# The loop over batches 1 to 5 of a language model's towers, written out

### Which function is being tuned?

```python
h = embed[hash(x)] @ proj_w.T * scale                 # (8, 1024, 256)
xn = layernorm(h)
q, k, v = heads(xn)                                   # rotary features in half of q and k
att = softmax(where(causal, q @ k.T / 4, -inf))
h = h + (att @ v).reshape(b, t, 256) @ Wc
x2 = layernorm(h)
h = h + experts(x2) + shared(x2)                      # top 2 of 8, capacity 2560
```

### Which lines change?

The loop statement for the hardware becomes a loop that runs while the program is built. Batches 1 to 5 stand in the program one behind the other, `b` is an integer in each, and with it every value that is waited on and every address that depends on the batch is a constant. The helper `alone` then adds no increments. Work, tiles and order on each engine stay the same.

```diff
             batch(0, 2)
-            with eng.Fori(1, B - 2) as b:
+            for b in range(1, B - 2):
                 batch(b, 2)
             batch(B - 2, 1)
             batch(B - 1, 0)
```

### What does the profiler show before the change?

How to read it: one execution, slowest core, us unless ns; L and a number is a source line. 1 busy time by engine, 2 the same in 40 slices (tenths; PEclk the granted TensorE clock), 3 DMA queues, 4 the chain that set the end, 5 groups by cost and what they waited for, 6 DMA issues and landing times. The chain is left out here.

```text
span 2412.9 us, 41819 instructions
## 1 busy us (share of the span) xinstructions
PE 2071.9 (86%) x13253; PEld 1335.4 (55%) x13253; DVE 1513.6 (63%) x2905; ACT 1057.6 (44%) x1556; POOL 648.8 (27%) x959
## 2 busy tenths in 40 slices
PE   4598998998998998998998999759977998999890
PEld 4444364463454454454454443448766887888680
DVE  3587778777777777777778785372213454544463
ACT  1305646646646646646646556421113343433110
POOL 2103213213113113113112211126670100000776
PEclk9769999999999999999999999879988999999995
DMA  3425414514514514514414522135654243332786
GB/s 108 107 43 127 106 56 108 136 56 109 133 58 109 129 58 113 128 57 115 127 56 110 119 66 76 64 128 195 223 185 153 96 139 123 112 105 79 245 245 198
DMA packets 185408, 283.44 MB, mean 117 GB/s; under 512 B 22940, under 2 KB 152604, under 8 KB 178972
## 3 DMA queue, kind: packets, MB, share of 16 engines
q1 hardware_dynamic: 170876, 245.30, 36.5%
q0 software_dynamic: 14336, 35.67, 4.7%
HBM read 145.79 MB, written 135.00 MB: 116 GB/s over the span
## 5 line engine op out<-in xcount | busy, mean ns | idle before, releaser
L1033 DVE TENSOR_REDUCE mx<-sm 128x1 f32<-128x512 f32 (+3 forms) x1216 | 744.4, 656 | 133.2 <-PE sm L619 130.6
L840 ACT ACTIVATE prob<-st 128x1024 f32<-128x1024 f32 (+3 forms) x768 | 594.9, 812 | 345.1 <-PE st L665 338.6
L619 PE MATMUL sm<-ka,qa 96*128 96x128 bf16 (+3 forms) x2304 | 445.3, 286 | 51.6 <-DVE mx L1033 26.8
L665 PE MATMUL st<-qa,ka 99*128 99x512 bf16 (+3 forms) x1536 | 388.2, 336 | 40.2 <-ACT prob L840 16.0
L916 POOL TENSOR_SCALAR_AFFINE_SELECT prob<-prob 128x256 f32<-128x256 f32 x512 | 207.8, 407 | 796.3 <-ACT prob L840 791.6
L619 PEld LDWEIGHTS sm<-ka,qa 96*128 96x128 bf16 x2304 | 191.6, 100 | 354.5 <-DVE mx L1033 224.9
L680 PE MATMUL pv<-prob,v 128*32 128x512 f32 (+3 forms) x3072 | 329.4, 501 | 1.5 <-POOL prob L916 0.8
L665 PEld LDWEIGHTS st<-qa,ka 99*128 99x128 bf16 x1536 | 132.0, 99 | 194.9 <-ACT prob L840 81.0
L1492 POOL DMA_INDIRECT room<-expert_out,idx x128 | 127.7, 998 | 141.2 <-DMA expert_out<-eo 98.5
L899 POOL TENSOR_TENSOR parts<-prob,parts 128x512 bf16<-128x512 f32 x64 | 74.4, 1162 | 339.3 <-ACT parts L799 138.2
L1470 POOL DMA_INDIRECT queues<-row,idx x128 | 128.0, 1000 | 59.8 <-issue 38.0
(11 more groups left out here) (215 smaller groups left out, 3477.7 us busy)
## 6 DMA issues: line engine op xcount, KB each, us to landing
qk_parts<-parts SPq DMA_DIRECT2D x64, 384.0 KB, 3.1
ka<-qk_parts SPq DMA_DIRECT2D x192, 128.0 KB, 8.1
queues<-zero SPq DMA_DIRECT2D x32, 640.0 KB
xg<-queues SPq DMA_DIRECT2D x40, 512.0 KB, 3.9
expert_out<-eo SPq DMA_DIRECT2D x40, 512.0 KB, 2.9
qa<-qk_parts SPq DMA_DIRECT2D x32, 384.0 KB, 7.3
h_rows<-hx SPq DMA_DIRECT2D x8, 1024.0 KB, 4.4
qa<-qk_parts SPq DMA_DIRECT2D x32, 256.0 KB, 7.9
```

The costliest lines, as they stand in the source:

```text
L619: ins = pe.matmul(sm[:, max_bank(k), w * x:w * (x + 1)], qa[0:AUG, slot, hh, P * i:P * (i + 1)], ka[0:AUG, slot, hh, k0:k0 + w], start=par ...
L665: ins = pe.matmul(st[:, hh, off:BANK], ka[0:AUG + PARTS, q, hh, P * j:P * (j + 1)], qa[0:AUG + PARTS, q, hh, BANK * c + off:BANK * (c + 1) ...
L840: a(prob[:, n % 4, :, off:BANK], st[:, 2 * p:2 * p + 2, off:BANK], ACT.Exp).then_inc(a_exp.sem, 1)
L1033: nc.vector.tensor_reduce(mx[:, heads[0]:heads[-1] + 1, i, part], sm[:, max_bank(k), 0:w * len(heads)].rearrange("p (h k) -> p h k", k=w), ...
```

### What were the times without the change?

| What | us |
|---|---|
| Median of 3 runs | 2420.69 |
| Lowest and highest | 2419.4 and 2423.99 |
| The profiled execution's own time | 2414.65 |
| Its span in the profile | 2412.9 |
| TensorE matmuls busy | 2071.9 (86%) |
| VectorE busy | 1513.6 (63%) |
| ScalarE busy | 1057.6 (44%) |
| GpSimd busy | 648.8 (27%) |
| Mean granted TensorE clock | 0.937 of full speed |

### What was predicted before the run?

In the towers TensorE, busy nine tenths of the time in close exchange with VectorE and ScalarE, was taken as the bound; 13.5 us for jumps plus 4.5 us for register waits took 2420.7 to 2402.7 us, range 2394 to 2411 us.

### Faster or slower?

| What | Before | After |
|---|---|---|
| Median of 6 runs, us | 2418.0 | 2405.34 |
| Lowest and highest, us | 2414.33 and 2423.99 | 2401.18 and 2407.79 |
| The profiled execution's own time, us | 2414.65 | 2405.02 |
| Its span, us | 2412.9 | 2403.2 |

The account below looks back on a forecast made before the run.

Parts of the forecast that it names:

- the two terms of the prediction: Batches 1 to 5: four jumps back give back 13.5 us, register waits within units 4.5 us.
- first step: Loop boundary, last copies of v to next kept sum: 17.61 us against batch 6's 14.23 us, 3.4 us per jump.
- first term: Batch boundaries of the loop: four jumps back at 3.4 us each give back 13.5 us.
- second term: Register waits within units: 49.26 us against 48.83 us in batch 6, about 0.9 us per batch, 4.5 us for five.
- The way to a slower kernel: Instruction delivery: 1.93 us stall in each of 20 units loses 39 us, giving 2441 us; slower by over 0.2% had chance 0.04.

### Why was the prediction right in direction and range, and too large in size?

The prediction gave 2402.7 us, 18 us less than the 2420.7 us of the first three runs of before. The change runs at 2405.34 us against 2418.0 us: a gain of 12.7 us, with the time inside the range of 2394 to 2411 us and the gain seven tenths of what was forecast. In the two traces, which lie 9.7 us apart, the two terms of the prediction gave 11.3 + 4.3 = 15.6 us of the 18; other stretches of the towers, which it put at nothing, took back 8.6 us, and the experts ran 2.7 us shorter. That last number is spread and not an effect: the experts took 872.8 to 878.1 us over eight profiles, 877.3 and 873.9 us in the two of the kernel before.

**The main cause of the gain is the stall of TensorE at its jump back, which is gone.** The prediction's first step, that each jump costs time because the loop's boundary (from the last copies of v to the next kept sum on ScalarE) takes 17.61 us where the already written-out batch 6 takes 14.23 us, held. With the batches one behind the other but every wait still on a register the kernel took 2404.78 us against 2420.15 us, as fast as the change. With the loop kept and only a prefetch hint for its jump it took 2412.18 us. With TensorE alone written out it took 2410.67 us, with the other four engines written out and TensorE looping 2413.42 us against 2416.19 us. In the traces the four boundaries sum to 69.85 us in the loop, 59.33 us with the hint, 58.55 us with TensorE alone written out, 68.49 us with TensorE alone looping, and 58.56 us in the change.

TensorE stood still for 1.93 us behind the jump with nothing but issue ahead of it (in the matmuls of the maxima, not in the scores as the prediction has it, and between two matmuls of one group that has no wait inside), the queue that carries TensorE's instructions moved a packet at 549.3 us, about 0.1 us after the first matmul of the new turn, and with the hint alone both that packet and the hole were gone. In all eight profiles the two go together: the packet behind the first matmuls and the hole of 1.3 to 2.2 us stand at each of the four boundaries in the three profiles where TensorE jumps without the hint, and neither stands at any in the other five. That TensorE waits for this packet, because the code at the jump's target comes with it, is the author's reading; no trace shows what a packet holds.

**The first term was put at 13.5 us and measured 11.3 us.** The comparison took its base, 14.23 us, from one boundary of batch 6, where the granted clock (third number from the right) was 1.00:

```profile
1275.52:1289.75 14.23, 11.16 (x97) 5.40 (x97) 10.25 (x22) 9.27 (x16) 4.48 (x9) 1.00 0.85 166
```

In the traces of the change the boundaries came out at 14.2 to 15.4 us and at 14.2 to 16.0 us, with the clock below 1.00 in three of four each time. The prediction took the 3.4 us for the jump alone; part of them goes with the clock. Two boundaries of the hinted loop, both without a hole, took 16.03 us at a clock of 0.79 and 14.16 us at 1.00, a price of 1.9 us for the low clock. In the first profile of the kernel before the boundaries with the hole took 17.3 to 17.6 us at 0.80 or 0.81, which is 1.2 to 1.6 us above the 16.03 us without it. How much of the low clock is the stall's doing is not shown. Of 20 boundaries without TensorE's stall, in five profiles, nine kept 1.00, nine had 0.88 or 0.89, and two had 0.79; of the 12 with it, in three profiles, ten had 0.80 or 0.81 and two 0.90. The lengths do not overlap: 14.16 to 16.03 us without the stall, 16.88 to 18.31 us with it.

**The step that failed is in the second term, 4.5 us for register waits that constants would save, with the waits in the rest of the batch put at nothing.** Inside the units the constants did save 4.3 us over five batches. In `back` and `front2` they cost time, about 2.4 us in the two traces. `back` and `front2` take 218.0 and 218.1 us in the two profiles of the change, against 213.8 to 216.1 us in the four profiles in which every engine waits on registers there, and 216.4 and 216.7 us in the two kernels that mix. The front hands results between ScalarE and VectorE in one long chain, and three of its handovers are longer with a constant. In the kernel before (timeline, with the idle time in brackets):

```profile
539.58 0.69 DVE L1018 TENSOR_TENSOR prob<-rot,parts 128x512 f32<-128x512 f32 x1 [0.70 <-ACT parts L801]
540.30 0.63 ACT L803 ACTIVATE parts<-prob 128x512 bf16<-128x512 f32 x1 [0.76 <-DVE prob L1018]
...
541.45 0.69 DVE L1009 TENSOR_TENSOR prob<-st,parts 128x512 f32<-128x512 f32 x1 [1.18 <-ACT parts L797]
```

After:

```profile
894.42 0.60 ACT L797 ACTIVATE parts<-st 128x512 bf16<-128x512 f32 x1 [0.82 <-DMA qk_parts<-parts]
...
1079.13 0.69 DVE L1018 TENSOR_TENSOR prob<-rot,parts 128x512 f32<-128x512 f32 x1 [0.77 <-ACT parts L801]
1079.86 0.63 ACT L803 ACTIVATE parts<-prob 128x512 bf16<-128x512 f32 x1 [0.83 <-DVE prob L1018]
...
1081.10 0.69 DVE L1009 TENSOR_TENSOR prob<-st,parts 128x512 f32<-128x512 f32 x1 [1.28 <-ACT parts L797]
```

The same three handovers grow by 0.07, 0.07 and 0.10 us, and a quarter of the front takes 5.98 us (1081.10 - 1075.12) instead of 5.82 us (541.45 - 535.63). This is no chance of one place: the first two read 0.70 and 0.76 us in all four quarters of batches 1 to 5 (once 0.69) in the five profiles in which ScalarE and VectorE wait on registers, and 0.77 and 0.83 us in all of them in the three in which they wait on constants. The two cleanest batches of each kernel took 42.56 and 42.57 us in this stretch before and 43.06 and 43.04 us after. Why such a handover takes longer with a constant stays open. In three of the five batches ScalarE also waits 0.7 to 0.8 us for the store of the query parts to land, as the row at 894.42 us shows; the kernel before has that in some batches as well (1.36 us at 719.62 us), and its cause stays open. On balance the runs show no gain from constant waits: 2404.78 us with registers in straight code, 2407.94 us for the change beside it on the same chip, ratios to before of 0.9933 (0.9910 to 0.9957) and 0.9951 (0.9936 to 0.9965).

**A third part of the gap is time given back later.** The stretch between units 2 and 3 is the same work in all kernels, yet its five instances sum to 118.1 and 118.8 us in the change and 115.8 and 115.2 us before, with the granted clock at 0.86 in more of them. That the low clock moves there when the stall at the boundary goes is what eight profiles agree on (114.3 to 115.8 us in three with TensorE's stall, 117.8 to 119.7 us in five without); no run changed the clock alone, so the link is not shown as a cause. The start, the boundaries into batches 1 and 6, the rest of batch 6 and batch 7 lie outside the loop or at its edges and yet took 3.9 us more in the trace of the change; no run explains that either.

**The way to a slower kernel**, that straight code five times as long would stall as the jump does, did not come: no matmuls of the maxima wait on issue any more where 7.5 us had gone to it before, the units take 48.83 us instead of 49.26 us, and the instruction queues moved 1.95 MB instead of 2.47 MB.

### What carries over to other kernels?

In this kernel, whose loop body is a whole batch of some 180 us, every jump back of TensorE cost 2.6 to 2.8 us (the four boundaries lost 10.5 us with the hint and 11.3 us with TensorE alone written out), and those of the other engines hid behind it (58.55 us with them, 58.56 us in the change). Where a trace shows an engine on the critical path idle on issue just behind a loop's jump, and a packet of its instruction queue there, write out that engine's loop, or give the jump a prefetch hint, which kept the short program and won 8 us of the 12 to 13. Waits on register values needed no such care here (2404.78 us with them in straight code, 2407.94 us without). Where a written-out batch serves as a control for the loop, read its granted clock beside its length, and compare all stretches of the body and not only the one in which the control wins.

### What did the runs show of the hardware?

- A jump back cost TensorE a hole of about 1.9 us (7.5 us in four) behind the first few matmuls of the new turn, and VectorE stood idle for about 3.1 us (12.4 us in four) before its first reduction. VectorE's was hidden: with TensorE alone written out the four boundaries took 58.55 us, as in the change.
- The prefetch hint took away both the hole and the packet of TensorE's instruction queue between the jump and the hole, and 10.5 us of the four boundaries (69.85 to 59.33 us), at the price of one instruction per engine and turn (41844 instead of 41819 instructions).
- The granted clock fell to 0.50 of full speed behind idle times of 2.3 to 2.5 us and some 0.7 to 1.2 us of matmuls, but not at every boundary. It stayed there for 6.8 us with the hole, and without it for 3.4 us in the change and for 6.8 us in the hinted loop, where that cost about 1.9 us against a boundary at full clock (16.03 us at 0.79, 14.16 us at 1.00).
- A handover from ScalarE to VectorE or back was 0.07 to 0.10 us longer with a constant wait than with a register wait in the front's chain, while a pair of units was 0.43 us shorter with constants on all engines and 0.50 us shorter with constants on all but TensorE.
